# Rounding of the last stage's weights moved to ScalarE and GpSimd in the last steps of the second attention, and the scale of the hidden rows applied in the square

## The edit

Before, ScalarE took the magnitudes of the four parts of the weights in steps 4 to 7, and VectorE raised them to the floor, added the scaled value and subtracted, in steps 5 to 8. Now ScalarE takes the magnitudes and also writes the scaled values, in steps 28 to 31; VectorE raises the magnitudes to the floor at the end of the same steps 28 to 31; GpSimd adds and subtracts in its steps 29 to 32. VectorE's maxima of the weights move from steps -1 and 0 to steps 0 and 1, and the two turns of these maxima on TensorE to a later place in steps 2 and 3. In the second pass of the last block, the scale is given to the square instead of to the rectification, so that only the first square waits for it. VectorE waits for the four rounded parts before it writes the first chunk of X8.

```diff
--- before.py
+++ after.py
@@ -466,7 +466,7 @@
     M = {n: sem("m_" + n) for n in mnames}
 
     fnames = ("mxt", "mxr", "mxs", "tp_ready", "xf_ready", "am_done", "amx", "ams", "abs_ready", "c_done", "sx_ready", "u_done", "x8_ready",
-              "wam", "was", "wabs", "wc_done", "wu_done", "w8_ready", "hm_done",
+              "wam", "was", "wabs", "wsx", "wc_done", "wu_done", "w8_ready", "hm_done",
               "hr", "fs", "h_ready", "r_ready", "hs_ready", "hc_done", "hu_done", "h8_ready", "y_ready", "y_done")
     F = {n: sem("f_" + n) for n in fnames}
 
@@ -737,6 +737,16 @@
                                 pool.wait_ge(d_ys[i], 16 * len(range(i, NGG, 2)))
                         for n in range(asked(t) + (2 if t >= 1 else 0), asked(t + 1)):
                             gather(8 * HT + n)
+                        if NT - 3 <= t < NT + 1:
+                            rounded_weights(t - NT + 3)
+
+            def rounded_weights(n):
+                part = slice((n % 2) * 2 * CH, (n % 2 + 1) * 2 * CH)
+                pool.wait_ge(F["wsx"], n + 1)
+                pool.wait_ge(F["wc_done"], n + 1)
+                pool.tensor_tensor(UW8[n % 2], UW8[n % 2], CW8[n % 2], ALU.add).then_inc(F["wu_done"], 1)
+                pool.wait_ge(F["wu_done"], n + 1)
+                pool.tensor_tensor((WF8, WP8)[n // 2].rearrange("p k f -> p (k f)")[:, part], UW8[n % 2], CW8[n % 2], ALU.subtract).then_inc(F["w8_ready"], 1)
 
             def asked(t):
 
@@ -799,6 +809,7 @@
                     act.wait_ge(F["w8_ready"], n - 1)
                 src = (WF, WP)[n // 2][:, (n % 2) * 2 * CH:(n % 2 + 1) * 2 * CH]
                 act.activation(CW8[n % 2], src, ACT.Abs, scale=FS[:, 18 + n // 2:19 + n // 2]).then_inc(F["wabs"], 1)
+                act.activation(UW8[n % 2], src, ACT.Copy, scale=FS[:, 12 + n // 2:13 + n // 2]).then_inc(F["wsx"], 1)
 
             def high(t):
                 act.wait_ge(LNA["out"], NT + t + 1)
@@ -867,8 +878,8 @@
                         act.wait_ge(F["tp_ready"], t - 3)
                         act.copy(XF[:, :, bass.ds((t - 4) * P, P)], bank[7][:, 0:H].rearrange("p (k t) -> p k t", k=KT)).then_inc(F["xf_ready"], 1)
 
-                    if layer == 1 and known(t) and 4 <= t < 8:
-                        weight_magnitudes(t - 4)
+                    if layer == 1 and known(t) and NT - 4 <= t < NT:
+                        weight_magnitudes(t - NT + 4)
 
                 sweep(act, step, LAST[layer], 12 if layer else 4)
 
@@ -978,7 +989,6 @@
 
             for c in range(NCH):
                 magnitudes(c)
-            act.wait_ge(F["fs"], 1)
 
             def squares(c, j):
 
@@ -987,13 +997,15 @@
                     act.wait_ge(F["r_ready"], n + 1)
                     if past(c, 1):
                         act.wait_ge(F["hu_done"], n + 1 - NFP)
-                    act.activation(HS[:, f * 2 * CH:(f + 1) * 2 * CH], R[f % 2], ACT.Square).then_inc(F["hs_ready"], 1)
+                    elif f == 0:
+                        act.wait_ge(F["fs"], 1)
+                    act.activation(HS[:, f * 2 * CH:(f + 1) * 2 * CH], R[f % 2], ACT.Square, scale=FS[:, 22:23]).then_inc(F["hs_ready"], 1)
 
                 for f in range(NFP):
                     if past(c, 1) or f >= 2:
                         act.wait_ge(F["hs_ready"], c * NFP + f - 1)
                     act.wait_ge(F["h_ready"], NCH * NF // FGRP + c * NF + 2 * f + 2)
-                    act.activation(R[f % 2], bank8[:, f % 2 * 2 * CH:(f % 2 + 1) * 2 * CH], ACT.Relu, scale=FS[:, 22:23]).then_inc(F["r_ready"], 1)
+                    act.activation(R[f % 2], bank8[:, f % 2 * 2 * CH:(f % 2 + 1) * 2 * CH], ACT.Relu).then_inc(F["r_ready"], 1)
                     if f:
                         square(f - 1)
                 square(NFP - 1)
@@ -1056,21 +1068,17 @@
                     dve.wait_ge(F["was"], 2)
                     dve.tensor_scalar(FS[:, 18:20], FS[:, 12:14], GRID, None, ALU.mult).then_inc(F["was"], 1)
 
-            def quantise(src, inv, cc, uu, n, kind):
-
-
-                dve.wait_ge(F[{"w": "wabs", "": "abs_ready"}[kind]], n + 1)
-                dve.tensor_scalar(cc, cc, FLOOR, None, ALU.max).then_inc(F[kind + "c_done"], 1)
-                dve.wait_ge(F[kind + "c_done"], n + 1)
-                dve.scalar_tensor_tensor(uu, src, inv, cc, ALU.mult, ALU.add).then_inc(F[kind + "u_done"], 1)
-
-            def weight_rounding(n):
-                part = slice((n % 2) * 2 * CH, (n % 2 + 1) * 2 * CH)
-                src = (WF, WP)[n // 2][:, part]
-                dst = (WF8, WP8)[n // 2].rearrange("p k f -> p (k f)")[:, part]
-                quantise(src, FS[:, 12 + n // 2:13 + n // 2], CW8[n % 2], UW8[n % 2], n, "w")
-                dve.wait_ge(F["wu_done"], n + 1)
-                dve.tensor_tensor(dst, UW8[n % 2], CW8[n % 2], ALU.subtract).then_inc(F["w8_ready"], 1)
+            def quantise(src, inv, cc, uu, n):
+
+
+                dve.wait_ge(F["abs_ready"], n + 1)
+                dve.tensor_scalar(cc, cc, FLOOR, None, ALU.max).then_inc(F["c_done"], 1)
+                dve.wait_ge(F["c_done"], n + 1)
+                dve.scalar_tensor_tensor(uu, src, inv, cc, ALU.mult, ALU.add).then_inc(F["u_done"], 1)
+
+            def weight_floor(n):
+                dve.wait_ge(F["wabs"], n + 1)
+                dve.tensor_scalar(CW8[n % 2], CW8[n % 2], FLOOR, None, ALU.max).then_inc(F["wc_done"], 1)
 
             def normalise(t):
                 if t >= 2:
@@ -1237,12 +1245,12 @@
                     widened(-4, 0)
                     for t in range(-3, LAST[layer] + 1):
                         second_step(t, t % NKD)
-                        if -1 <= t < 1:
-                            weight_scales(t + 1)
+                        if 0 <= t < 2:
+                            weight_scales(t)
                         if 2 <= t < 4:
                             weight_scales(t)
-                        if 5 <= t < 9:
-                            weight_rounding(t - 5)
+                        if NT - 4 <= t < NT:
+                            weight_floor(t - NT + 4)
 
             attention(0, A[0])
 
@@ -1574,8 +1582,9 @@
                 cc, uu = CX[c % NCX], UX[c % NCX]
                 halves = lambda ap: ap.rearrange("p (k t) -> p k t", k=KT)
                 if c == 0:
-                    quantise(XF[:, :, 0:CH], FS[:, 11:12], halves(cc), halves(uu), c, "")
+                    quantise(XF[:, :, 0:CH], FS[:, 11:12], halves(cc), halves(uu), c)
                     dve.wait_ge(F["u_done"], 1)
+                    dve.wait_ge(F["w8_ready"], 4)
                     dve.tensor_tensor(X8[:, :, 0:CH], halves(uu), halves(cc), ALU.subtract).then_inc(F["x8_ready"], 1)
                 else:
 
@@ -1725,11 +1734,6 @@
                     j = q % 2
                     if layer == 0 and known(t) and t == NT + 1:
                         turn(0)
-                    if layer == 1 and known(t) and t == 2:
-                        pe.wait_ge(F["wam"], 2)
-                        turned_maxima(FS[:, 1:3], 1)
-                    if layer == 1 and known(t) and t == 3:
-                        spread_maxima(2, 1)
                     if inside(t - 2):
 
                         pe.wait_ge(a["pvs_ready"], t - 1)
@@ -1779,6 +1783,11 @@
                         for k in range(KT):
                             mm = pe.matmul(bank[6][:, H:2 * H], ONT[j][:, k, :], wc[:, k, :], start=False, stop=(k == KT - 1))
                         mm.then_inc(a["y_ready"], 1)
+                    if layer == 1 and known(t) and t == 2:
+                        pe.wait_ge(F["wam"], 2)
+                        turned_maxima(FS[:, 1:3], 1)
+                    if layer == 1 and known(t) and t == 3:
+                        spread_maxima(2, 1)
                     if layer == 1 and inside(t - 4):
 
                         pe.wait_ge(LND["out"], t - 3)
```

## What the kernel has to compute

```python
def _fp8_matmul(x2d, w):
    scale_x = jnp.maximum(jnp.max(jnp.abs(x2d)) / FP8_MAX, 1e-06)
    scale_w = jnp.maximum(jnp.max(jnp.abs(w)) / FP8_MAX, 1e-06)
    x8 = (x2d / scale_x).astype(jnp.float8_e4m3fn)
    w8 = (w / scale_w).astype(jnp.float8_e4m3fn)
    out = jnp.matmul(x8.astype(x2d.dtype), w8.astype(x2d.dtype).T)
    return out * (scale_x * scale_w)

h = _fp8_matmul(x2d, w_fc)      # w_fc: 1024 x 256
h = jnp.square(jax.nn.relu(h))
out = _fp8_matmul(h, w_proj)    # w_proj: 256 x 1024

x = x + jnp.tanh(g_xattn[1]) * _L1_xattn_ref(_layernorm(x, axis=-1), ctx_512, ctx_512, L1_xattn_Wc, L1_xattn_bc)
x = x + jnp.tanh(g_ffn[1]) * _L1_ffn_ref(_layernorm(x, axis=-1), L1_ffn_w_fc, L1_ffn_w_proj)
```

## The kernel as it stood

| what | value |
|---|---|
| time, median of 3 runs | 1590.16 us (1589.74 to 1600.01) |
| the profiled execution: its time / its span | 1601.34 us / 1599.5 us |
| busy: PE, DVE, ACT, POOL | 945.7, 1038.9, 689.2, 693.9 us |
| 1180 to 1240 us (steps 4 to 9 of the second attention): PE, DVE, ACT, POOL busy | 43.49, 55.40, 29.20, 38.36 us of 60 |
| 1410 to 1446 us (steps 28 to the last): PE, DVE, ACT, POOL busy | 27.77, 22.47, 16.11, 4.57 us of 36 |
| 1510 to 1570 us (second pass): PE, DVE, ACT, POOL busy | 44.27, 57.53, 46.26, 0 us of 60 |

### Its profile

How to read it: one execution, slowest core, us unless ns; L and a number is a source line. 1 busy time by engine, 2 the same in 40 slices (tenths; PEclk the granted TensorE clock), 3 DMA queues, 4 the chain that set the end, 5 groups by cost and what they waited for, 6 DMA issues and landing times. The chain is left out here.

```text
span 1599.5 us, 30917 instructions
## 1 busy us (share of the span) xinstructions
PE 945.7 (59%) x9394; PEld 669.8 (42%) x9394; DVE 1038.9 (65%) x2507; ACT 689.2 (43%) x1306; POOL 693.9 (43%) x761
## 2 busy tenths in 40 slices
PE   6799841202112106888847767667567677686776
PEld 3455421101111105777736555556344444452244
DVE  6699873413323216999926665567669675778898
ACT  4699831202111104666524443345334343454474
POOL 4477656656666660000051333341567666416200
PEclk9899955555555558999969787789788877897998
DMA  5977622222222225888857676676822222200011
GB/s 147 259 226 225 196 80 88 77 81 86 86 85 86 87 97 178 272 251 265 264 166 221 194 221 205 203 220 217 198 76 80 80 79 79 56 1 1 0 39 66
DMA packets 198001, 221.49 MB, mean 138 GB/s; under 512 B 44845, under 2 KB 176750, under 8 KB 197614
## 3 DMA queue, kind: packets, MB, share of 16 engines
q1 hardware_dynamic: 173294, 152.72, 31.7%
q0 software_dynamic: 24576, 67.14, 13.5%
HBM read 114.66 MB, written 105.12 MB: 137 GB/s over the span
## 5 line engine op out<-in xcount | busy, mean ns | idle before, releaser
L1812 PE MATMUL bank<-arena,region 128*128 128x128 f16 x2496 | 247.3, 239 | 49.3 <-issue 33.6
L1812 PEld LDWEIGHTS bank<-arena,region 128*128 (+1 forms) x2496 | 185.9, 107 | 65.6 <-issue 57.8
L767 POOL DMA_INDIRECT xs<-V x176 | 170.1, 967 | 91.9 <-issue 51.4
L1894 PE MATMUL bank<-arena 128*128 128x128 f16 x1536 | 166.5, 233 | 42.4 <-DMA arena<-xs 24.4
L1812 PE MATMUL bank<-arena 128*128 128x65 f16 x192 | 16.4, 243 | 236.3 <-ACT arena L883 193.3
L941 ACT COPY arena<-bank 128x1024 f16<-128x1024 f16 x96 | 96.6, 1007 | 122.2 <-PE bank L1894 71.7
L1523 DVE COPY arena<-bank 128x1024 f16<-128x1024 f16 x96 | 65.3, 680 | 112.1 <-PE bank L1894 72.1
L1285 DVE SCALAR_TENSOR_TENSOR x<-bank,arena,x 128x256 f32<-128x256 f32 x32 | 15.4, 481 | 185.1 <-remote 126.3
L1923 PE MATMUL bank<-region,arena 128*128 x384 | 99.3, 292 | 58.4 <-DVE arena L1553 44.5
L1894 PEld LDWEIGHTS bank<-arena 128*128 128x128 f16 x1536 | 112.1, 105 | 51.1 <-DMA arena<-xs 27.6
L821 ACT ACTIVATE arena<-bank 128x512 f32<-128x512 f32 x192 | 108.2, 605 | 55.0 <-PE bank L1706 35.9
(11 more groups left out here) (234 smaller groups left out, 2487.2 us busy)
## 6 DMA issues: line engine op xcount, KB each, us to landing
arena<-xs SPq DMA_DIRECT2D x384, 128.0 KB
ys<-arena SPq DMA_DIRECT2D x96, 512.0 KB
xs<-idx SPq DMA_DIRECT2D x52, 256.0 KB, 3.1
arena<-in_wpairs SPq DMA_DIRECT2D x32, 256.0 KB, 2.9
arena<-in_wpairs SPq DMA_DIRECT2D x64, 128.0 KB, 3.1
out<-arena SPq DMA_DIRECT2D x7, 512.0 KB, 2.9
xs<-idx SPq DMA_DIRECT2D x8, 384.0 KB, 3.5
xs<-V POOLq DMA_INDIRECT x176
```

The lines of the kernel that those rows point to most:

```text
L767: pool.indirect_dma_start(xs[half_of(t)], bass.IndirectOffsetOnAxis(ap=at_row[:, t, n % 8:n % 8 + 1], axis=0), ROW[t % NROW], None).then_i ...
L1812: mm = pe.matmul(o, lhs(a, w, k), rhs(a, w, k), start=(n == 0), stop=(n == 3 * KT - 1))
L1894: mm = pe.transpose(tpm[q // 2][:, q % 2, m, :], RAW[g % 2][:, q, m * P:(m + 1) * P], rcv("ident"))
```

## Forecast, written ahead of the run

VectorE was taken to set the pace in steps 5 to 8, GpSimd after the change, with a new VectorE wait in steps 28 to 31; 1590.2 - 6 + 9 - 2 gave about 1591 us, range 1582 to 1600 us.

## Timing with the edit

The kernel needs nearly the same time, 0.45% more.

The changed kernel takes 1598.43 us (median of 42 runs) against 1589.0 us of the kernel before (42 runs); the ratio is 1.0045, with a 95% interval of 1.0027 to 1.0063. The two medians lie 9.4 us apart; the ratio leaves out the slow executions, those over 1.5% above the fastest of their kernel, and by it the changed kernel is slower by about 7 us, within the forecast 1% and inside the range. A second set of runs gave a ratio of 1.0044 (1.0001 to 1.0087). Since the kernel before, compared with itself, once gave 0.9954, a single set would not show a loss of this size; two sets and the stretches of the traces do.

The account below looks back on a forecast made before the run.

Parts of the forecast that it names:

- the forecast 1%: Whole kernel: chance 0.90 for a time within 1%, 0.05 for faster and 0.05 for slower by over 1%.
- The last steps: Steps 28 to 31: VectorE's floor waits for ScalarE's magnitude, next reduction 3.9 us later, 2.3 us a step stays, 9 us lost.
- The 1.6 us a step: Steps 28 to 31: some 1.6 us of each 3.9 us delay falls into VectorE's idle time and slack before TensorE.
- GpSimd's additions: Last steps: GpSimd's additions for the rounding lie beside VectorE's new wait and add nothing to the sum.
- The gain in steps 5 to 8: Second attention, steps 5 to 8: GpSimd's gathers then hold VectorE up, so 1.5 us a step, 6 us gained.
- the 12.7 us of work taken off VectorE: Steps 5 to 8: the change takes 12.7 us of rounding work off VectorE, of which only 6 us is gained.
- The 2 us for the first two rectifications: Last block: the first two rectifications, 2.12 us of the chain, no longer wait for the scale, 2 us gained.
- The forecast sum: Whole kernel: 1590.2 - 6 + 9 - 2, about 1591 us.

## Afterwards

### Why the prediction was right in its range and where its terms were off

The prediction was no change worth 1%, at 1591 us within 1582 to 1600 us; the kernel takes 1598.4 us. The main cause of the loss is the one it named. At the end of each of the steps 28 to 31, VectorE raises a magnitude to the floor that ScalarE has only just written at the end of the same step, behind its last copy. VectorE idled 14.9 us ahead of the four floors, and the last stretch, from the start of step 28 to ScalarE's first magnitude of x, took 50.9 us instead of 37.4 us. With the floor alone put one step later, and all the work left on the same engines, it took 41.4 us: 9.6 us of the 13.6 us went with this wait. The kernel before, with ScalarE's magnitudes one step ahead of VectorE, did not have it.

That the total stayed within the range is in part luck. Three costs or gains were taken too favourably, and a gain of 3.3 us that the prediction did not have made up for some of it; without that gain the kernel would have ended, by an estimate from these two numbers, at about 1602 us (1598.4 + 3.3), beyond the range.

- **The last steps were put at 9 us (3.9 us of delay a step, of which 2.3 us stay), and they cost 13.6 us.** The arithmetic of one step was good: the reduction was foreseen 3.9 us late, and the floor ended it 3.28 us of idle time plus 0.69 us later. The 1.6 us a step that idle time and slack were to take up did not show. Step 28 became 3.8 us longer (8.2 instead of 4.4 us) before GpSimd had any rounding to do, step 29 4.0 us longer, and the rest of the stretch 5.8 us. The trace shows why slack read in one step can mislead: the floor was late, then the reduction (1415.12), TensorE's products (1417.10), ScalarE's last copy (1422.47), its next magnitude (1422.87), and so VectorE idled 5.09 us ahead of the next floor. The 9.6 us that went with the wait are near the 9 us; what the sum lacked is the next item.
- **GpSimd's additions were put at nothing, as work that lies beside all this; that was wrong.** While GpSimd added or subtracted, two of VectorE's norms and its floors of two steps were held until it had finished: 2.46 and 0.84 us for floors of 0.69 us, 1.43 and 1.98 us for norms of 0.41 us, about 4.5 us together. With GpSimd's work cut to one column but the wait kept, the stretch was 48.8 us, only 2.2 us shorter. Without any of the rounding it was 36.8 us. So the work that lies beside the wait, on three engines, costs the 4.6 us between 41.4 and 36.8 us; how they divide between stretched operations and ScalarE's 2.3 us a step was not separated.
- **The gain in steps 5 to 8, put at 6 us, was 3.6 us** (3.0 to 3.7 us over the pairs of traces). That it would stay far below the 12.7 us of work taken off VectorE was right, and so was the reason, that GpSimd's gathers then set the pace, for three of the four steps in the first trace: GpSimd went through them in 25.4 us without a gap of 1 us. In the fourth, VectorE stood still for 3.60 us and GpSimd then waited 3.65 us for it. What VectorE waited for stays open, since the profile names no engine of this core. Nor is the gain a steady one. In the three traces with VectorE's rounding in these steps it never stood still like this, and they took 40.8 to 40.9 us; in the five traces without it VectorE stood still for 2.3, 4.9, 4.9, 5.0 and 11.9 us, and they took 36.5 to 38.0 us and, with the 11.9 us, 42.3 us.
- **The 2 us for the first two rectifications were 0.9 us**, and about nothing in the second pair of traces. They no longer wait for the scale, but for TensorE's hidden rows, which came only 1 us before the scale.
- **A term was missing: 3 us gained in steps -1 to 4.** The largest value of the first weight was sought in step -1, where VectorE idled 3.63 and 3.86 us ahead of it, in the second trace by name for the load of a weight; one step later it idled 0 and 1.56 us. All six traces with the moved maxima show 50.9 to 52.1 us there, both traces of the kernel before 54.5 and 54.8 us. The turns on TensorE were moved in the same six kernels, and their share was not separated.

In the first trace of each kernel the sum is 13.6 - 3.6 - 3.3 - 0.9 = 5.8 us slower, beside the 7 us (4.3 to 10 us) of the timed runs: the ratio's interval times 1589 us. The forecast sum was 1 us slower. The 4.8 us between the sums are 4.6 us for the last steps, 2.4 us for steps 5 to 8 and 1.1 us for the rectifications, less the 3.3 us of the missing term. In the second trace of each the same stretches give 16.3 - 3.0 - 2.7 - 0.2 = 10.4 us.

What stays open: steps 9 to 27 took 191 to 195 us in three kernels without VectorE's rounding in steps 5 to 8, all on one chip, and 183.4 us on that chip with it; elsewhere the changed kernel took 183.3 and 176.8 us there and the kernel before 181.6 and 178.0 us. So the gain was not given back in the changed kernel's own traces. The traces show where most of the difference lies: ahead of its reductions and reciprocals VectorE stood still, with no engine of this core named, for 46 to 51 us in those three, for 34 and 20 us in the changed kernel, and for 28 to 36 us in the others. Why, and whether by chance or by something of that chip, was not settled.

### What to carry to other kernels

When work is spread over the engines of a pipeline, look up in which order each engine meets it within a step: a consumer at the end of its step must not need what the producer writes at the end of the same step. One step of distance took 9.6 us off a stretch of 50.9 us here, with the same work on the same engines; the whole time, which scatters by as much, did not show it. Price such a wait around the whole ring of engines, and take the places where an engine is little busy with care: in the last steps no engine was busy for more than 28 of 37.4 us, and work put there still lengthened them.

### What the runs showed of the hardware

Two kinds of VectorE's operations on fp32 numbers, the floor (128 x 1024) and the norm (128 x 256), waited for GpSimd's additions and subtractions as if for a lock. A floor issued 0.43 us after GpSimd's subtraction and ended 0.54 us after it, and a norm did much the same. The timeline of the changed kernel for it, and for the reverse order:

```profile
1430.57 2.90 POOL L749 TENSOR_TENSOR region<-region 128x1024 bf16<-128x1024 f32 x1
...
1437.94 2.35 POOL L749 TENSOR_TENSOR region<-region 128x1024 bf16<-128x1024 f32 x1
...
1438.46 1.98 DVE L1042 TENSOR_SCALAR arena<-x,mv,rs 128x256 f32<-128x256 f32 x1
...
1440.47 0.42 DVE L1228 TENSOR_REDUCE AM<-arena 128x1 f32<-128x256 f32 x1
```

The norm began at 1438.46 and ended at 1440.44, 0.15 us after GpSimd's subtraction at 1440.29. The subtraction at 1430.57 began 0.01 us after a floor of 0.69 us and took 2.90 instead of 2.35 us, so the later of the two pays. Not every operation was held: with the floor put one step later, a reduction of 128 x 256 at 1464.87 and a statistics operation at 1465.20, both inside a subtraction of GpSimd (1464.76 to 1467.10), kept their 0.42 us. The Trainium skill says this in "SBUF — State Buffer", section "Who interferes with whom": VectorE and GpSimd share a pair of ports that one instruction holds until it ends, `tensor_scalar` can take it and `tensor_reduce` on trn2 cannot. The numbers of this trace agree in both orders, and the reduction at 1464.87 agrees too.

TensorE's products after an idle time of 4.48 us took 1.98 us instead of 1.08 us for the same eight, and over the last stretch the granted clock was 0.86 of full speed in the changed kernel and 0.94 in the kernel before. So this wait in front of TensorE cost 0.9 us more than its own length; with the floor put one step later the clock of the stretch was 0.93.

The whole time of one kernel differed from itself by 0.46% in its median ratio over 12 and 23 runs, more than the 95% interval allows. The stretch of the last steps repeated within 0.7 us (37.4 and 36.6 us) and 2.0 us (50.9 and 53.0 us), which is why it could show what the whole time could not.
